# A decoder layer on one core: cross queries spread by one-hot products, context loads moved ahead in the queue, and the first half's way from cross attention to normalised rows put into the third pass

### Which function is being tuned?

```python
x = x + self_attention(layernorm(x), causal=True)     # x (1, 1024, 128), 16 heads of 8, low-rank Q, K, V
x = x + cross_attention(layernorm(x), ctx)            # ctx (1, 6404, 128), 16 heads of 8, no mask

def cross_attention(q_in, kv):
    q, k, v = q_in @ Wq, kv @ Wk, kv @ Wv             # per head
    w = softmax((q * 8 ** -0.5) @ k.T)                # 1024 x 6404 for each of 16 heads
    return (w @ v) @ Wo

x = x + ffn(layernorm(x))

def ffn(x):                                           # three 128 <-> 384 products
    x = act_qdq(x)                                    # scale = max|x| / 32767 over the WHOLE tensor
    up, gate = act_qdq(x @ wu.T), act_qdq(x @ wg.T)   # weights in 4 bits, blocks of 32
    gate = act_qdq(gate * fixed_qdq_u16(sigmoid(gate)))
    return act_qdq(gate * up) @ wd.T
```

### What does the change do?

- Cross queries of half 0: pairs 0 to 3 are spread by 12 one-hot products and copied by ScalarE; only pairs 4 to 7 still go by way of DRAM, and TensorE waits for them later (at `SELF_LAST`). The one-hot matrices of queries move out of `PR` into `wT`.
- TensorE now reads the flag ahead of its wait for those queries. The maximum over partitions that makes the flag is now a transposing product and a VectorE reduction; before, GpSimd made it with `partition_all_reduce`.
- GpSimd works on half 0's query parts before it finishes and stores the last context chunk.
- The loads of context chunks 4, 5 and 6 are queued ahead of the stores and spreads of self attention's half 1.
- The pause in the maxima, from step 32 on, is 4 steps long and was 12; the stage has 73 steps and had 77.
- Half 0's transposes back, division, projection, residual and normalisation are done during the third pass, at 14 to 23 units behind its start. VectorE's own exponentials in that pass begin at group 17 in place of 8, so it does 28 groups where it did 29; the other goes to ScalarE.
- At the end, half 1's root is taken by ScalarE (a table for it is asked for as soon as the last exponential is issued), and a `partition_all_reduce` of constants is issued on GpSimd ahead of the first one whose result is needed. The maximum of the normalised rows is taken by halves.

```diff
-SLOTS, HALF_GAP = 77, 12
-REDUCED_AT, TURNED_AT, OUT_AT = {16: 0, 32: 1, 60: 2}, {18: 0, 34: 1, 62: 2}, {40: 0, 56: 1}
+SLOTS, HALF_GAP = 73, 4
+REDUCED_AT, TURNED_AT, OUT_AT = {16: 0, 32: 1, 52: 2}, {18: 0, 34: 1, 54: 2}, {40: 0, 56: 1}
...
+HALF_STEPS = dict(back0=56, back1=57, attn_t=59, project=61, norm_t=64, query=66, norms=69, flag=71)
+
+
+LATE_STEPS = dict(back0=8, back1=11, attn_t=14, project=17, norm_t=24, query=27, norms=32, flag=36)
...
-FIRST_V, QUARTERS, VECTOR_LAG = (20, 8, 8), (0, 4, 8, 11), 30
+FIRST_V, QUARTERS, VECTOR_LAG = (20, 17, 8), (0, 4, 8, 11), 30
+
+LAST_STEPS = dict(back0=14, back1=17, attn_t=20, project=23)
...
-        spread = prf.bitcast(bf16)[:, 0:2, :].rearrange("p u n -> p (u n)")[:, 0:6 * SPREAD_PAIRS * P].rearrange("p (w m a n) -> p w m a n", w=2, m=3, n=P)
+        spread = [t.bitcast(bf16)[:, 0:3 * SPREAD_PAIRS * P].rearrange("p (m a n) -> p m a n", m=3, n=P)
+                  for t in (prf[:, 0:2, :].rearrange("p u n -> p (u n)"), wT[:].rearrange("p t i -> p (t i)"))]
...
             store_parts(0)
             spread_parts(0, slice(SPREAD_PAIRS, NP))
+            for c in range(4, 7):
+                load_chunk(c)
             store_parts(1)
...
-                fill_queries(sp, 1, xq_spread[h], h)
-
-            for c in range(4, 7):
-                load_chunk(c)
...
-                pool.wait_ge(s["bound_col"], h + 1)
-                pool.partition_all_reduce(col[:, 2 + h:3 + h], col[:, h:h + 1], P, ABSMAX).then_inc(s["bound_all"], 1)
 
             for c in range(NCH):
-                chunk(c)
+                chunk_parts(c)
+                chunk_stored(c)
             root(1, 0)
-            chunk(NCH)
+            chunk_parts(NCH)
             cross_half(0)
+            chunk_stored(NCH)
             root(1, 1)
             cross_half(1)
-            for h in range(2):
-                root(2, h)
+            root(2, 0)
+            pool.partition_all_reduce(col[:, 23:24], eps[:], P, ABSMAX)
...
+            for p in range(SPREAD_PAIRS):
+                act.wait_ge(s["spread_queries"], SPREAD_PAIRS + p + 1)
+                act.activation(QQ[:, 0, p, :], ps[:, 5 + p % 3, :], ACT.Copy).then_inc(s["queries_copied"], 1)
...
+                if n == THIRD + LAST_STEPS["attn_t"] + 1:
+                    attention_copied(1, 0)
+            act.activation(junk[:, 0:1], eps[:], ACT.Sqrt).then_inc(s["junk"], 1)
+            attention_copied(1, 1)
+            act.wait_ge(s["junk"], 3)
+            act.wait_ge(ln[2]["var"], 2)
+            act.activation(std[:, 4:8], moments[:, 4:8, 1:2].rearrange("p t o -> p (t o)"), ACT.Sqrt, bias=eps[:]).then_inc(ln[2]["std"], 1)
...
-                if k == 0:
+                if k == 0 or (k, h) == (2, 1):
                     step(dve.reciprocal(rstd[:, 4 * h:4 * h + 4], std[:, 4 * h:4 * h + 4]))
...
-                dve.wait_ge(s["bound_all"], h + 1)
-                step(dve.tensor_scalar(col[:, 16 + h:17 + h], col[:, 2 + h:3 + h], -1.0 if force_exact else (SAFE / NATURAL) ** 2, None, ALU.is_gt))
+                dve.wait_ge(s["bound_row"], h + 1)
+                step(dve.reduce_max(col[0:1, 2 + h:3 + h], ps[0:1, half_bank(0, h, "flag"), 0:P], AX.X))
+                step(dve.tensor_scalar(col[0:1, 16 + h:17 + h], col[0:1, 2 + h:3 + h], -1.0 if force_exact else (SAFE / NATURAL) ** 2, None, ALU.is_gt))
                 dve.tensor_copy(flag[:, h:h + 1], col[0:1, 16 + h:17 + h]).then_inc(s["flag_ready"], 1)
...
+                    if left == 3:
+                        for a in range(2):
+                            attention_rows(1, 0, a)
+                        residual(1, 0)
+                        norm_rows(2, 0)
+                        dve.wait_ge(ln[2]["norm"], 1)
+                        rows_max(0)
                     left += 1
             for a in range(left, 6):
                 pass_out(a)
-            for h in range(2):
-                for a in range(2):
-                    attention_rows(1, h, a)
-            for h in range(2):
-                residual(1, h)
-            for h in range(2):
-                norm_rows(2, h)
+            for a in range(2):
+                attention_rows(1, 1, a)
+            residual(1, 1)
+            norm_rows(2, 1)
 
...
-            dve.tensor_reduce(col[:, 8:9], XN[:], AX.XY, ALU.max, apply_absolute_value=True).then_inc(s["am_col"], 1)
+            rows_max(1)
+            dve.reduce_max(col[:, 8:9], col[:, 20:22], AX.X).then_inc(s["am_col"], 1)
...
+                if at == steps["flag"]:
+                    pe.wait_ge(s["bound_col"], h + 1)
+                    mm(ps[0:1, half_bank(0, h, "flag"), 0:P], col[:, h:h + 1], ident[:], start=True, stop=True).then_inc(s["bound_row"], 1)
...
             def check_bound(qb):
 
-                pe.wait_ge(xq_spread[qb], 192)
                 pe.wait_ge(s["flag_ready"], qb + 1)
                 exact = pe.value_load(flag[0:1, qb:qb + 1], min_val=0, max_val=1)
                 with pe.If(exact > 0):
+                    pe.wait_ge(xq_spread[qb], 192)
+                    if qb == 0:
+                        pe.wait_ge(s["queries_copied"], 2 * SPREAD_PAIRS)
                     slow_scores(qb)
-
-            pe.wait_ge(s["m_reduced"], len(EARLY))
+                if qb == 0:
+                    pe.wait_ge(s["queries_copied"], 2 * SPREAD_PAIRS)
+                else:
+                    pe.wait_ge(xq_spread[1], 192)
+
             for event in CHUNK_STEPS[-2:]:
                 pe.wait_ge(*chunk_freed_by(*event))
-            pe.wait_ge(s["bound_col"], 1)
+            pe.wait_ge(s["xq_lo"], 1)
+            for p in range(SPREAD_PAIRS):
+                if p == 3:
+                    pe.wait_ge(s["queries_copied"], SPREAD_PAIRS + 1)
+                for m in range(3):
+                    last = mm(ps[:, 5 + p % 3, :], spread[1][:, m, p, :], part[:, m, halves[0]], start=m == 0, stop=m == 2)
+                last.then_inc(s["spread_queries"], 1)
+            pe.wait_ge(s["m_reduced"], len(EARLY))
             pe.wait_ge(s["zeros_spread"], 32)
             check_bound(0)
...
+                if (g, k) == (SELF_LAST, 0):
+                    pe.wait_ge(xq_spread[0], 192)
...
+                if n == THIRD + LAST_STEPS["back0"]:
+                    back(1, 0, 0)
+                if n == THIRD + LAST_STEPS["back1"]:
+                    back(1, 0, 1)
+                if n == THIRD + LAST_STEPS["attn_t"]:
+                    attention_t(1, 0)
+                if n == THIRD + LAST_STEPS["project"]:
+                    project_out(1, 0, w_ox)
                 if n in WEIGHTS_BEHIND:
                     weights_turn(WEIGHTS_BEHIND.index(n))
-            for h in range(2):
-                pe.wait_ge(s["x_out"], 2 * h + 2)
-                for a in range(2):
-                    back(1, h, a)
-            for h in range(2):
-                attention_t(1, h)
-            for h in range(2):
-                project_out(1, h, w_ox)
-
-
-            for h in range(2):
-                norm_t(2, h, h)
+            norm_t(2, 0, 0)
+            pe.wait_ge(s["x_out"], 4)
+            for a in range(2):
+                back(1, 1, a)
+            attention_t(1, 1)
+            project_out(1, 1, w_ox)
+            norm_t(2, 1, 1)
             keep_warm(8, 7)
```

More of the change, by code:

```diff
@@ L48 @@
 PRE, PRE_UNITS = 4, 32
-SLOTS, HALF_GAP = 77, 12
-REDUCED_AT, TURNED_AT, OUT_AT = {16: 0, 32: 1, 60: 2}, {18: 0, 34: 1, 62: 2}, {40: 0, 56: 1}
+SLOTS, HALF_GAP = 73, 4
+REDUCED_AT, TURNED_AT, OUT_AT = {16: 0, 32: 1, 52: 2}, {18: 0, 34: 1, 54: 2}, {40: 0, 56: 1}
 SPREAD_PAIRS = 4
-HALF_STEPS = dict(back0=56, back1=57, attn_t=59, project=61, norm_t=64, query=66, norms=69)
-LATE_STEPS = dict(back0=8, back1=11, attn_t=14, project=17, norm_t=24, query=27, norms=32)
+HALF_STEPS = dict(back0=56, back1=57, attn_t=59, project=61, norm_t=64, query=66, norms=69, flag=71)
+LATE_STEPS = dict(back0=8, back1=11, attn_t=14, project=17, norm_t=24, query=27, norms=32, flag=36)
 WEIGHTS_BEHIND = (188, 192, 196)
@@ L196, in build @@
             neg_rows self_ready self_exp self_pv self_out xq_ready xq_hi xq_rem xq_mid xq_lo xsq x_norm xq_stored
-            bound_col bound_all flag_ready xs_ready x_exp x_pv x_closed x_out v_scores v_bits v_step v_exp v_pv
+            bound_col bound_row flag_ready xs_ready x_exp x_pv x_closed x_out v_scores v_bits v_step v_exp v_pv
             am_col am_all up_ready up_copied gate_ready gate_copied gate_q sig_raw sig_done
@@ L290, in build @@
         PLACE = {u: n for n, u in enumerate(XU)}
+        THIRD = PLACE[(HALF_1, 0)]
         def products_behind():
@@ L424, in half_bank @@
             if k:
-                return 2 * h + (name in ("back1", "project"))
+                return 2 + (name in ("back1", "project")) if h else 7
             if h:
                 return 6
-            return 4 if name in ("back1", "project", "query") else 3
+            return 4 if name in ("back1", "project", "query", "flag") else 3
         def slow_done(qb):
@@ L505, in cross_queries @@
```

(31 more changed lines are left out.)

### What did one profiled run look like?

One profiled execution on the slowest core, in us unless ns is written; L12 is line 12 of the kernel. 1 busy time (PEld: TensorE's weight loads), 2 busy tenths in 40 slices (PEclk: granted clock), 3 DMA queues, 4 the chain that ended last, 5 costly groups with the idle time before them and its releaser, 6 DMA issues.

```text
span 1028.8 us, 16211 instructions
## 1 busy us (share of the span) xinstructions
PE 907.6 (88%) x6278; PEld 229.7 (22%) x6289; DVE 624.1 (61%) x1057; ACT 836.2 (81%) x969; POOL 84.9 (8%) x102
## 2 busy tenths in 40 slices
PE   7858884799999999999999989999999999998613
PEld 3423341111111122221121211211211111222302
DVE  6633386122222400024999965999992899998497
ACT  4524740699999999999999989999999999997140
POOL 4612552000000000010000000000000000000100
PEclk8955995799999999999999999999999999999766
DMA  4630512001001000003110110110110110110000
GB/s 107 156 100 24 146 47 54 14 24 36 24 25 35 20 25 1 1 24 70 36 35 25 32 28 21 36 35 25 36 32 24 36 31 17 35 32 1 0 0 21
DMA packets 54171, 37.78 MB, mean 37 GB/s; under 512 B 10428, under 2 KB 52864, under 8 KB 54080
## 3 DMA queue, kind: packets, MB, share of 16 engines
q1 hardware_dynamic: 51384, 31.60, 12.3%
q0 software_dynamic: 1632, 4.92, 1.8%
q10 hardware_dynamic: 1072, 0.15, 0.1%
HBM read 28.71 MB, written 7.87 MB: 36 GB/s over the span
## 4 chain that ended last, share of the span: by engine, by line
ACT 51%; issue 20%; PE 17%; DVE 6%; SPq 3%; DMA 2%; POOL 1%; POOLq 0%; another core or an unknown queue 0%; DVEq 0%
ACT PR L827 47%; PE ps L1488 5%; PE ps L1680 2%; SPq L225 2%; ACT PR L825 2%; PE ps L1465 2%; PE ps L1468 1%; ACT PR L786 1%; PE ps L1363 1%; DVE col L1214 1%; PE ps L1372 1%; PE ps L1445 1%; PE ps L1760 1%; DMA self_k_parts<-kpart 1%; SPq L216 1%
## 5 line engine op out<-in xcount | busy, mean ns | idle before, releaser
L827 ACT ACTIVATE PR<-ps 128x1024 f32<-128x1024 f32 x758 | 696.9, 1256 | 30.1 <-PE ps L1680 30.0
L1488 PE MATMUL ps<-PR,VC 128*18 128x512 f32 x3032 | 401.7, 602 | 0.9 <-ACT PR L827 0.8
L1680 PE MATMUL ps<-QQ,KX 50*128 50x512 bf16 x1516 | 276.8, 387 | 31.4 <-issue 17.5
L1680 PEld LDWEIGHTS ps<-QQ,KX 50*128 50x128 bf16 x1516 | 69.2, 93 | 412.8 <-ACT PR L827 370.7
L1025 DVE CUSTOM_DVE_ANT_0 ps<-ps,cmask 128x512 f32<-128x512 f32 (+3 forms) x128 | 60.8, 513 | 93.4 <-PE ps L1445 93.3
L1027 DVE TENSOR_REDUCE mx<-ps 128x1 f32<-128x512 f32 x64 | 42.7, 687 | 70.5 <-PE ps L1445 70.4
L1488 PEld LDWEIGHTS ps<-PR,VC 128*18 128x18 f32 x3032 | 50.9, 96 | 116.7 <-issue 99.9
L1445 PE MATMUL ps<-KS,QQ 48*128 48x512 bf16 (+1 forms) x192 | 55.1, 376 | 11.1 <-DVE mhigh L1025 3.6
L628 POOL TENSOR_SCALAR veps<-moments 128x4 f32<-128x4 f32 x4 | 1.0, 252 | 765.7 <-DVE moments L870 765.7
L1143 DVE TENSOR_SCALAR C<-ps 128x512 int32<-128x512 f32 x56 | 38.5, 687 | 34.7 <-PE ps L1697 34.7
L825 ACT ACTIVATE PR<-ps 128x1024 f32<-128x1024 f32 (+3 forms) x64 | 49.9, 977 | 4.5 <-PE ps L1468 4.5
(11 more groups left out here) (184 smaller groups left out, 804.7 us busy)
## 6 DMA issues: line engine op xcount, KB each, us to landing
KX<-ctx_k_parts SPq DMA_DIRECT2D x128, 72.0 KB
KX<-ctx_k_parts SPq DMA_DIRECT2D x128, 48.0 KB
ctx_k_parts<-cpart POOLq DMA_DIRECT2D x24, 192.0 KB, 3.1
C<-in_ctx SPq DMA_DIRECT2D x12, 256.0 KB, 3.1
KX<-ctx_k_parts SPq DMA_DIRECT2D x128, 24.0 KB
QQ<-q_parts SPq DMA_DIRECT2D x36, 64.0 KB
q_parts<-part SPq DMA_DIRECT2D x4, 384.0 KB, 2.7
self_k_parts<-kpart SPq DMA_DIRECT2D x4, 192.0 KB, 3.3
```

The source lines that it names most:

```text
L827: act.activation(PR[:, at, :, :], ps[:, b:b + 2, :], ACT.Exp, bias=BIAS0, scale=NATURAL).then_inc(s["x_exp"], 1)
L1488: last = mm(ps[32 * c:32 * c + 18, bank, lo:HALF], window, rows[c // 2][:, c % 2, lo:HALF], start=start and e == 0, stop=bool(stop and e = ...
L1680: last = mm(ps[:, b + a, :], KX[head_rows(a), j % 3, 2 * e + k, at:at + P], QQ[head_rows(a), qb, 4 * hb + 2 * e + k, :], start=True, stop= ...
```

### What were the times without the change?

| | before |
|---|---|
| median of 3 runs | 1029.59 us (1023.2 to 1030.54) |
| profiled execution, its own time | 1030.63 us |
| span of the profile | 1028.8 us |
| TensorE busy | 907.6 us (88%) |
| ScalarE busy | 836.2 us (81%) |
| VectorE busy | 624.1 us (61%) |
| GpSimd busy | 84.9 us (8%) |
| exponentials of the long loop (L827 and L825) | 758 + 64, 746.8 us |
| first scores of the long loop (L1680) | 186.38 us from the start |
| last products of the long loop (L1488) | end at 946.8 us |
| mean granted TensorE clock, as a share of full speed | 0.926 |

### What was predicted before the run?

Chains of waits were taken to bound the first stage and the end, ScalarE the loop between. 1029.6 - 14 (first stage with entry) + 3 (loop) - 9 (end) = 1009.6 us, say 1010 us, between 1002 and 1020 us.

### What happened to the run time?

Change in run time: -3.0%.

| | before | after |
|---|---|---|
| median of 4 runs | 1029.55 us | 996.61 us (996.21 to 999.05) |
| ratio, 95% interval | | 0.9696 (0.966 to 0.9732) |
| profiled execution, its own time | 1030.63 us | 996.99 us |
| span of the profile | 1028.8 us | 995.2 us |

What follows compares the result with a forecast made beforehand.

Steps and rivals of the forecast that it cites:

- The wait for a context chunk: First stage: loads queued in front end TensorE's 9.57 us wait; later stores and self units leave 5 us gained.
- Eight more steps of maxima: First stage: eight steps of maxima placed in the former pause take about 3 us back.
- The entry: Last query part to first scores, 20.0 us: store, reload and flag reading give way to products and copies; 10 us go.
- GpSimd's new order: Entry to the loop: GpSimd's new order gives 2 us more.
- The loop loses 3 us: Long loop: two more exponentials on ScalarE of 0.92 us each, half 0's copy of 0.6 us and small waits.
- the danger that was named: Third pass: TensorE stands some 13 us for half 0's chain on VectorE; with other losses 1039 us; slower by over 1%: 0.02.
- The end: After the loop: 6.3 us saved up to the maximum over partitions and 2.8 us on up products, about 9 us.
- Rows and maximum: End: with half 1 alone, rows and maximum run 947.1 to 957.5 us, then a 0.6 us reduction: 6.3 us saved.
- up products: End: the twelve take 5.2 us instead of 8.16 us, with TensorE hardly idle before them: 2.8 us saved.
- a lack of preparation: End: GpSimd seems to get ready for 4 us before the maximum over partitions; made ready in advance it takes 0.6 us.

### Why was the prediction wrong?

The direction was right and the gain was too small: 20 us were forecast, 33 us measured. The main cause of the measured outcome is the entry to the long loop. From half 0's last query part to the first scores of cross attention passed 20.0 us before and 7.8 us after, 12.2 us of a difference of 33.6 us between the two profiled spans. Two parts of it were shown by runs. The one-hot products in place of store and reload are worth 6.9 us: with the queries by way of DRAM again, the flag still read first, 14.7 us passed and the kernel took 1007.0 us. Reading the flag ahead of the wait for the queries is worth the other 5 us: done alone in the kernel before, it left 14.9 us there. Next come the end, 8.4 us, and the context loads in front of the queue, 5.5 us to the first self unit (4.9 us when they alone were put back, 1000.4 us for the kernel).

Two things that the prediction did not see make most of the miss. The step that the long loop would lose 3 us failed: it took 1.5 us less, because a gap of 3.7 us in the kernel before was gone. And the kernel before had been read in an execution whose clock came back late in the first stage, which is some 4 to 5 us that no change had to bring. Two more steps had the wrong size: the eight steps of maxima cost about 1 us and not 3, and the entry gained 12.2 us and not 10.

Point by point:

- **The wait for a context chunk, 5 us gained.** Right, within a scatter of its own size: 5.5 us between the two profiles, but the first self unit began between 63.1 and 69.3 us in the six profiled executions with the loads in front, and between 69.8 and 71.0 us in the four with them behind. As forecast, not all of the 9.57 us went, because the lengthened queue delivers the shift rows later; TensorE waits 3.51 us for them.
- **Eight more steps of maxima cost 3 us.** Mis-sized: 1.2 us by the run that gave the pause its 12 steps again. That is a rough figure, as the granted clock differs there from execution to execution: the time from the first self unit to the query product was 82.9 to 84.8 us in six executions with the short pause and 83.5 to 84.2 us in three with the long one. Those steps also had a use that the prediction missed. With the long pause put back in the changed kernel, TensorE was still at maxima for 7.5 us after the queries were ready, and the first scores came 4.3 us later; the kernel took 1003.1 us. Before the change that was hidden behind the way through DRAM: TensorE's last maxima ended at 172.1 us, and the queries were back at 181.4 us.
- **The entry, 10 us gained.** Mechanism right, size 2.2 us short. The prediction let the reading of the flag go on costing its 5 us behind the copies. Read ahead of the wait, it overlaps with the copies, and 1.88 us of issue remain. The products and copies took 5.9 us, where 5 were forecast. With the order turned back in the changed kernel 3.92 us remain, so there the order is worth 2 us; in the kernel before it was worth 5.
- **GpSimd's new order, 2 us gained.** Right: 2.3 us. From query product to last query part passed 7.6 us in all three profiled executions with the old order and 5.3 us in all seven with the new one; no run takes it alone.
- **The loop loses 3 us.** This step failed: it took 1.5 us less. The extra cost is real (with half 0's way back behind the loop and one group fewer on ScalarE the loop took 3.1 us less), and the danger that was named, TensorE standing some 13 us in the third pass for half 0's way, did not come. What was overlooked is that ScalarE stood for 2.30 + 1.36 = 3.7 us at the start of the third pass before, because TensorE did nothing for 3.0 us at the reading of the second flag; the description of the kernel before calls ScalarE busy without a gap in the loop, and that is not so. (The loop without this gap took 756.1 and 756.4 us in two variants of the kernel before and 758.8 us in the changed kernel, so the 3 us that were forecast are 2.4 to 2.8 us.) Neither the changed kernel nor any of the eight variants of the two kernels had it. Half 1's queries could not be the cause: their reload was issued by 477 us, and the flag was read at 601 us. The kernel before with only four more warming products at its start lost the standing and 4 us. The order of flag and wait is not the cause either: turned back in the changed kernel it brought no gap. So the gain came from where TensorE's instructions happened to lie, which was luck; nothing in the change aims at it.
- **A stage read at a slow draw of the clock.** No step of the prediction allows for it. From the first self unit to the query product passed 88.4 us before and 84.7 us after, though the maxima cost 1.2 us more there. In the profile before, TensorE was granted 0.50 of its clock (1.2 GHz) from the context wait until about 99.3 us:

```profile
82.00:86.00 4.00, 3.78 (x15) 0.99 (x16) 0.71 (x3) 0.97 (x2) 0.26 (x1) 0.50 0.38 98
...
94.00:98.00 4.00, 3.53 (x22) 1.34 (x20) 1.12 (x8) 1.73 (x3) 0.00 (x0) 0.50 0.00 0
98.00:102.00 4.00, 3.31 (x24) 1.28 (x24) 0.97 (x2) 2.32 (x5) 1.41 (x2) 0.84 0.00 0
```

  The changed kernel had full speed (2.4 GHz) from about 80 us:

```profile
78.00:82.00 4.00, 4.00 (x18) 0.91 (x10) 1.41 (x4) 1.03 (x3) 0.00 (x0) 0.67 0.11 35
82.00:86.00 4.00, 2.88 (x26) 1.50 (x24) 2.02 (x8) 2.09 (x5) 2.15 (x2) 1.00 0.00 0
```

  (Stretch and its length, busy us and instructions of TensorE, its weight loads, VectorE, ScalarE, GpSimd; then the granted clock, the DMA share and GB/s.) The change did not cause this. Two variants of the kernel before that leave this stage as it was (the flag read first; four more warming products) had full speed from about 82 and 81 us, and took 84.2 and 83.6 us for it; the changed kernel with the loads put back behind had the same wait of 9 us and full speed from 85.5 us. So some 4 to 5 us of the difference between the two profiles is a draw: the kernel before took 1021.6 to 1032.7 us from run to run, and its medians beside the later experiments were 1025.3 to 1026.3 us where 1029.55 us had been the base. This part of the 33 us is luck of the comparison, too. Why the clock comes back at different times in the same work stays open.
- **The end, 9 us gained.** Right in size: 8.4 us. Rows and maximum 6.2 us (forecast 6.3), up products 2.2 us (forecast 2.8). But two reasons given were wrong. The up products were to run at full speed because TensorE would hardly be idle before them. It was still at half clock when they began, and was granted full speed 1.4 us in; they took 6.0 us and not 5.2:

```profile
930.00:936.00 6.00, 4.30 (x12) 2.06 (x13) 4.71 (x13) 0.28 (x1) 0.36 (x1) 0.50 0.00 0
936.00:938.00 2.00, 2.00 (x5) 0.89 (x5) 0.00 (x0) 0.00 (x0) 0.00 (x0) 0.65 0.00 0
938.00:940.00 2.00, 2.00 (x6) 0.94 (x5) 0.33 (x1) 1.02 (x1) 0.00 (x0) 1.00 0.00 0
```

  (With half 0's way put back behind the loop, TensorE was granted 0.95 over the first 2 us of these products, and they took 5.3 us.) And the 4 us before the reduction over partitions answered were ascribed to a lack of preparation, and the reduction of constants issued in advance to the cure. Without that reduction the kernel took 997.5 us and the needed one answered at once. By the traces, what helped was that GpSimd no longer computes half 1's root just ahead of it: before, the reduction started about 6 us after that root. Of the 8.4 us, 4.2 us come from moving half 0's way into the loop, which costs 3.1 us there. So that move brings 1.1 us net by the traces; with it undone the kernel took 999.4 us, 2.8 us more, in four runs that scatter by 11 us. The other 4.2 us of the end, with ScalarE's root among them, were not taken apart.

Added up: the early clock 5.0 us (3.8 us of difference plus the 1.2 us of maxima; 4.3 and 4.8 us by the two variants of the kernel before), the standing in the third pass 3.7 us, the entry 2.2 us, the maxima 1.8 us, the start of the loop 0.8 us (8.4 us from its first exponential to the unbroken run before, 7.6 us after) and 0.7 us in smaller terms, less 0.6 us at the end, make the 13.6 us that the forecast missed.

What lies behind the standing is supported, not shown. Among the transfers of the kernel before between 601 and 605 us is one of instructions (count, MB, share of the engines), at about 602.2 us, in the middle of the standing:

```profile
q8 instruction: 1, 0.02, 1.5%
```

The kernel before with four more warming products fetched its nearest blocks at about 594.2 and 597.5 us, and the gap of 0.32 us there ended at 596.98 us; no block falls into it. The Trainium skill, page "Runtime: NRT & Kernel Launch", section "Instruction fetch mechanics", says that instructions are fetched in blocks of 16 KiB, in sequence, and that a taken branch whose target lies outside the window held in the engine must wait for a fetch. The reading of the flag ends in a branch over the long slow path, and a shift by four products was enough to remove 2.7 us of the wait. The trace agrees with the rule by the block at 602.2 us; it does not record which engine the block was for.

### What carries over to other kernels?

Put what an engine must only decide (a flag, a branch) ahead of its wait for data, so that the decision runs while the data is under way. Before a gap at a branch is explained by the program's order, shift the instructions by a few harmless ones and look again, and compare the granted clock of the same stage in more than one execution before a difference between two profiles is given a cause. A large gain in a much-changed kernel is worth taking apart: here moving half 0's way into the third pass brought about 1 of 33 us, and some 8 us came from a late clock and a gap in the kernel before that the change does not touch.

### What did the runs show of the hardware that was not expected?

- GpSimd's reduction over partitions starts 5.8 to 6.2 us after the last ordinary operation of that engine when it follows directly (5.90 and 6.08 us in the kernel before, 5.94 and 5.81 us in it with the flag read first, 6.11 and 6.17 us with four more warming products), and within 0.15 us of its input when the 6 us had passed in waiting (0.09 us in the changed kernel, 0.14 us without the reduction of constants).
- One and the same TensorE branch cost 3.0 us or 0.3 us, by four products' difference in the place of the instructions, in one trace of each.
- TensorE waited 7.3 to 10.3 us for the context chunk in the four profiled executions with the loads behind. From the end of that wait it stayed at half clock for 21.8, 21.9, 26.6 and 39.8 us, busy for 81 to 85% of the time, and returned to full speed at about 80.6, 81.9, 85.5 and 99.2 us. In the six executions with the loads in front, where no wait of this stage was longer than 5.7 us, TensorE was at half clock too, from 52.6 to 56.8 us on, for 20 to 27 us.
